# Places as distances on ScalarE, a compare with zero on VectorE, and moving columns in sets of four tokens

## The chip, the cores and the metric

One NeuronCore of a Trainium2 chip runs the whole program in one launch. The metric is the device time in microseconds of one execution. Five engines work side by side and are named as in the profile: PE (TensorE, with its weight loads as PEld), DVE (VectorE), ACT (ScalarE), POOL (GpSimd) and SP (SyncE, which issues DMAs here). They wait for each other through semaphores.

## The reference

The input is 2048 tokens of 256 features. Two blocks are added to it: attention with an adaptive norm and eight experts of which two are used per token; then a second gated mixture of experts, whose output goes through a layer with product keys. Only this last layer is touched by the change:

```
q = (x_norm @ wq).reshape(B, T, 8, 2, 128)
sim = einsum('bthpd,hkpd->pbthk', q, keys)          # 64 keys per half
s1, i1 = top_k(sim[0], 16);  s2, i2 = top_k(sim[1], 16)
all_scores = s1[..., :, None] + s2[..., None, :]    # 256 pairs, the 16 best are kept
final_idx = i1 * 64 + i2 of the 16 best             # one of 4096 experts
hidden = gelu(x_norm . expert_down[final_idx]) * relu(final_scores)
out = sum(hidden * expert_up[final_idx])
```

So each token picks 8 heads x 16 = 128 experts with a weight each.

## The kernel before, in words

The kernel gathers nothing in this layer. For a tile of 128 tokens it computes the hidden value of all 4096 experts (`hidden`, L1573), applies gelu (L1628), multiplies by a matrix G of 4096 weights per token that is zero where an expert was not picked (`weigh`, L1692), and multiplies by `expert_up` (`outputs`, L1558). There are 16 tiles (`NT`), and each is worked in 8 steps (`NS`) of 16 tokens (`SUB`), 128 steps in all.

G is built by sums on PE. An expert's index is split in a low place (0 to 127) and a high place (0 to 31, `NC`). For one token, 128 picks lie on the partitions. `lo` is a 128 x 128 matrix of ones where a pick's low place equals the column, `hi` is a 128 x 32 one for the high place, and `hw` is `hi` times the pick's weight, in three bf16 parts that add up to the f32 weight. The product of `lo` (stationary) and a part of `hw` (moving, 32 columns) is the token's G, so a token takes three matmuls and a step 48 (L1593), each with its own weight load.

DVE selects the top 16 of the scores (`select_dve`) for one and two tiles ahead, and `advance` works a counted number of its pieces off after each step (the quotas are written out by hand). Each tile's picks are turned on PE (L1582) from tokens on partitions to picks on partitions, and ACT copies them out of PSUM (`turn_over`, L1644 and L1645). `rest_parts_dve` (L1524 to L1535) splits the weights in three parts.

The order of a step k on each engine is written out in the loops:

- ACT: `place` for step k + 2 (L1637), which copies the low places of 16 tokens, each repeated 128 times, into `placed`, a buffer of which there is one; then gelu of the next tile's part k; at k = 5 the turn-over; at k = 2 and 3 a copy of scores (L1396).
- DVE: `weigh` of step k (L1692); then `spread` for step k + 2: `hi` (L1678), `lo` (L1681, after ACT's `lo_places`), `hw` (L1684); then pieces of the selection (L1408 to L1517).
- PE: half of the step's 48 sums, 8 outputs of the tile before, the other half, 16 matmuls of the next tile's hidden values; at k = 5 the turn; at k = 2 and 3 the scores (L1387).

`lo`, `hi` and `hw` have two buffers, by the step's parity. ACT's next `place` waits for `lo_made` of the step before, since `placed` is single. In memory `hw` is laid out as (part, high place, token), so a token's 32 moving columns are 16 bf16 elements, 32 bytes, apart. In the last tile there is no next tile: PE has only sums and outputs there, DVE no selection, and 64 outputs of the last tile follow at the very end.

Of the kernel before, what the change touches and what calls it, by code (L numbers as in the profile page):

```python
# [8 lines left out]
BF16 = mybir.dt.bfloat16  # L9
# [3 lines left out]
ALU = mybir.AluOpType  # L13
ACT = mybir.ActivationFunctionType
# [17 lines left out]
REG = 4096  # L32
NA = 4
NG = TOK // 512
NC, G2, SUB = PE_N // P, 2 * P, 16
GROUPS = TOK // G2
SPLIT = 4
PART = PE_N // SPLIT
# [32 lines left out]
def memory(nc, root):  # L71
# [122 lines left out]
    m.up = carve(NC, D)  # L194
    m.wkey = carve(KD, 2 * PH * PKEYS)
    m.xnT = carve(KD, TOK)
    m.placed = carve(P * SUB // 2).bitcast(BF16).rearrange("p (t a) -> p t a", t=SUB)
    m.iota_hi = m.iotag[:, :, :].rearrange("p j e -> p (j e)")[:, 0:NC * SUB // 2].bitcast(BF16).rearrange("p (a t) -> p a t", t=SUB)
    m.iota_lo = m.iotap[:, 0:P // 2].bitcast(BF16)
    attf = m.att[:, :, :].rearrange("p n d -> p (n d)")  # L200
    m.lo, m.hi, m.hw = [], [], []
    for n in range(2):
        o = n * 2048
        m.lo.append(attf[:, o:o + 1024].bitcast(BF16).rearrange("p (t a) -> p t a", t=SUB))
        m.hi.append(attf[:, o + 1024:o + 1280].bitcast(BF16).rearrange("p (a t) -> p a t", t=SUB))
        m.hw.append(attf[:, o + 1280:o + 2048].bitcast(BF16).rearrange("p (m a t) -> p m a t", m=3, t=SUB))
    m.sims, m.rest = [m.ht[0][:, :], m.tokens4[:, :]], m.ht[1][:, :]
    s0, s1 = m.hs[0][:, :], m.hs[1][:, :]
    m.top = s0[:, 0:256]
# [16 lines left out]
    m.prod2 = m.rest.bitcast(BF16).rearrange("p (m n) -> p m n", m=16)  # L226
    m.jh = lk[:, 2048:2176]
    m.bh = lk[:, 2176:2304]
    m.turn = [m.xg[0][:, n * P:(n + 1) * P].bitcast(BF16).rearrange("p (a n) -> p a n", a=2) for n in range(2)]
    m.wpart = [m.xg[1 + n][:, 0:P * 3 // 2].bitcast(BF16).rearrange("p (a n) -> p a n", a=3) for n in range(2)]  # L230
    m.wres = s0[:, 768:1024].rearrange("p (a n) -> p a n", a=2)
    m.sum8 = m.ybias_f[:, 0:512].bitcast(BF16).rearrange("p (m n) -> p m n", m=8)
    return m
# [1135 lines left out]

def iotax_pool(e, m, s):  # L1370
    e.wait_ge(s["y1_done"], GT)
    e.iota(m.iota_hi, [[1, NC], [0, SUB]], base=0, channel_multiplier=0, allow_small_or_imprecise_dtypes=True)
    e.iota(m.iota_lo, [[1, P]], base=0, channel_multiplier=0, allow_small_or_imprecise_dtypes=True).then_inc(s["iotax_ready"], 1)


# [171 lines left out]
def keyed_pe(e, m, s):  # L1547
    banks = m.banks

    def outputs(i, q):  # L1550
        if q == 0:
            e.wait_ge(s["weighed_hid"], NS * (i + 1))
            if i == 0:
                e.wait_ge(s["ld_up"], 16 * SPLIT)
            if i > 1:
                e.wait_ge(s["out_added"], i - 1)
        for c in range(CQ * q, CQ * (q + 1)):
            x = e.matmul(banks[:, B_OUT + i % 2, 0:D], m.hid[:, c, i % 2 * P:(i % 2 + 1) * P], m.up[:, c, :],  # L1558
                         start=(c == 0), stop=(c == NC - 1))
        x.then_inc(s[f"out{i % 2}_done"], 1)  # L1560

    def hidden(i, q):
        k = NQ * i + q
        b = B_HID + k % 2
        if k == 0:
            e.wait_ge(s["ld_down"], 16 * SPLIT)
            e.wait_ge(s["wkey_copied"], 4)
            e.wait_ge(s["xn_ready"], NT)
        if k > 1:
            e.wait_ge(s["gelu_done"], k - 1)  # L1570
        for h in range(CQ):
# [12 lines left out]

    def spread(i, k, tokens):
        n, step = k % 2, NS * i + k
        if tokens[0] == 0:
            e.wait_ge(s["hot_ready"], step + 1)
            if step > 1:
                e.wait_ge(s["weighed_hid"], step - 1)  # L1590
        for t in tokens:
            for part in range(3):
                x = e.matmul(banks[:, B_G + n, t * NC:(t + 1) * NC], m.lo[n][:, t, :], m.hw[n][:, part, :, t],  # L1593
                             start=(part == 0), stop=(part == 2))
        if t == SUB - 1:
            x.then_inc(s["g_done"], 1)

    for q in range(NQ):
        hidden(0, q)
    turn_over(0)  # L1600
    for i in range(NT):
        for k in range(NS):
            spread(i, k, range(0, SUB // 2))
            if i > 0:
                outputs(i - 1, k)
            spread(i, k, range(SUB // 2, SUB))
            if i + 1 < NT:
                hidden(i + 1, k)
                if k == TURN_AT:
                    turn_over(i + 1)  # L1610
            if i + 2 < NT and k in SIMILAR_AT:
                similar_pe(e, m, s, i + 2, SIMILAR_AT.index(k))
    for q in range(NQ):
        outputs(NT - 1, q)


def keyed_act(e, m, s):
    banks = m.banks

    def gelu(i, q):  # L1620
        k, slot = NQ * i + q, slice(i % 2 * P, (i % 2 + 1) * P)
        e.wait_ge(s["hid_done"], k + 1)
        if i > 1:
            e.wait_ge(s[f"out{i % 2}_done"], NQ * (i // 2 - 1) + q + 1)
        elif k == 0:

            e.wait_ge(s["mixed"], 2 * NT)
        e.activation(m.hid[:, CQ * q:CQ * (q + 1), slot], banks[:, B_HID + k % 2, :].rearrange("p (c t) -> p c t", c=CQ),  # L1628
                     ACT.Gelu).then_inc(s["gelu_done"], 1)

    def place(i, k):

        step = NS * i + k
        e.wait_ge(s["turn_copied"], i + 1)
        if step > 0:
            e.wait_ge(s["lo_made"], step)
        e.copy(m.placed, bcast(m.turn[i % 2][:, 1, k * SUB:(k + 1) * SUB], "p (t o) -> p t o", [P, SUB, P], o=1)  # L1637
               ).then_inc(s["lo_places"], 1)

    def turn_over(i):  # L1640
        e.wait_ge(s["packs_turned"], i + 1)
        if i > 1:
            e.wait_ge(s["weighed_hid"], NS * (i - 1))
        e.copy(m.wpart[i % 2][:, 0, :], banks[:, B_TR, 0:P])  # L1644
        e.copy(m.turn[i % 2].rearrange("p a n -> p (a n)"), banks[:, B_TR, P:3 * P]).then_inc(s["turn_copied"], 1)  # L1645

    for q in range(NQ):
        gelu(0, q)
    turn_over(0)
    place(0, 0)  # L1650
    place(0, 1)
    for i in range(NT):
        for k in range(NS):
            if k + 2 < NS:
                place(i, k + 2)
            elif i + 1 < NT:
                place(i + 1, k + 2 - NS)
            if i + 1 < NT:
                gelu(i + 1, k)
                if k == TURN_AT:  # L1660
                    turn_over(i + 1)
            if i + 2 < NT and k in SIMILAR_AT:
                similar_act(e, m, s, i + 2, SIMILAR_AT.index(k))


def keyed_dve(e, m, s, own, selections):
    banks = m.banks

    def spread(i, k):
# [17 lines left out]

    def weigh(i, k):
# [157 lines left out]
```

## Time and profile before

| | us |
|---|---|
| median of 3 runs (lowest, highest) | 1939.61 (1937.8, 1942.62) |
| the profiled execution | 1945.54 |
| its span | 1944.3 |
| busy: PE, DVE, ACT, POOL | 1734.6, 1284.6, 649.6, 140.6 |
| L1637, the copies of places on ACT, 128 | 242.8 |
| L1681, the compares of low places on DVE, 128 | 156.3 |
| L1684, the weighted copies on DVE, 128 | 122.2 |
| L1593, the sums on PE, 6144 | 407.6 |

The profile shows one execution. Its time is a little longer than its span and above the median of the three runs, so differences are worked out against the profiled execution and then carried over to the median. Busy times of matmuls are the sum of their durations less overlap; back-to-back matmuls overlap in part, so their spacing has to be taken from the timeline, where a row gives the start of a run of equal instructions, the time from the first start to the last end, and their number. The keyed stage described above begins about 1000 us into the span.

### The profile page before, as it was taken

What the parts mean: (1) busy time and instruction counts of PE and PEld (TensorE: products, weight loads), DVE (VectorE), ACT (ScalarE), POOL (GpSimd) and SP (SyncE); (2) the same over time, 40 slices, a digit from 0 to 9 for tenths busy, and PEclk for the clock granted to TensorE, in tenths of its full rate; (3) what the DMA queues carried; (4) which work ended last, traced back from release to release, by engine and by line L of the source; (5) the groups of instructions that cost most, each with busy time, mean ns of one, the idle gap of its engine ahead of it and who ended that gap; (6) DMA issues with size and microseconds to landing.
All of it is one profiled execution on the core that took longest, in us unless ns stands there. A gap on an engine that the chain in (4) does not pass through costs nothing.

```text
span 1944.3 us, 41256 instructions
## 1 busy us (share of the span) xinstructions
PE 1734.6 (89%) x15248; PEld 1538.6 (79%) x15248; DVE 1284.6 (66%) x5267; ACT 649.6 (33%) x1562; POOL 140.6 (7%) x167
## 2 busy tenths in 40 slices
PE   7876779999963999998458999999999999999999
PEld 3444569999953999998247888888889888888988
DVE  5994521111125232332599999999999999999973
ACT  4884123332331111111333333333333333333331
POOL 0000011111051111110500000000000000000000
PEclk9996579999965999999767999999999999999989
DMA  6000355555455677775520000000000000000000
GB/s 213 12 1 12 100 181 187 197 179 180 168 177 188 196 246 253 256 258 183 183 80 1 2 4 4 5 2 4 4 5 4 4 1 4 4 4 4 5 4 6
DMA packets 91004, 171.33 MB, mean 88 GB/s; under 512 B 7989, under 2 KB 43701, under 8 KB 90422
## 3 DMA queue, kind: packets, MB, share of 16 engines
q1 hardware_dynamic: 83990, 150.07, 23.0%
q0 software_dynamic: 6816, 18.62, 3.2%
q8 instruction: 124, 2.03, 0.4%
q14 instruction: 74, 0.61, 0.1%
HBM read 152.15 MB, written 16.52 MB: 87 GB/s over the span
## 4 chain that ended last, share of the span: by engine, by line
PE 47%; DVE 38%; issue 2%; DMA 2%; POOL 1%; ACT 1%; DVEq 0%; POOLq 0%
PE banks L1140 11%; PE banks L888 7%; PE banks L872 7%; PE banks L1593 5%; DVE att L1681 5%; PE banks L1558 4%; DVE att L1684 4%; PE banks L1165 3%; DVE hs L1426 3%; PE banks L1573 3%; DVE weights L1692 3%; DVE hs L1421 2%; DVE hs L1413 2%; DVE ybias L1471 2%; DVE weights L1467 2%
## 5 line engine op out<-in xcount | busy, mean ns | idle before, releaser
L1593 PEld LDWEIGHTS banks<-att 128*128 128x128 bf16 x6144 | 387.5, 116 | 46.3 <-issue 17.9
L1593 PE MATMUL banks<-att 128*128 128x32 bf16 x6144 | 407.6, 239 | 9.7 <-DVE att L1684 9.6
L1637 ACT COPY weights<-xg 128x2048 bf16<-128x2048 bf16 x128 | 242.8, 1897 | 376.9 <-DVE att L1681 376.9
L1573 PE MATMUL banks<-weights 128*128 128x128 f32 x2048 | 268.7, 288 | 0.8 <-ACT weights L1307 0.8
L1558 PE MATMUL banks<-weights 128*128 128x256 f32 x1024 | 260.5, 401 | 9.3 <-DVE weights L1692 9.3
L1573 PEld LDWEIGHTS banks<-weights 128*128 128x128 f32 x2048 | 252.2, 201 | 1.2 <-issue 1.2
L1558 PEld LDWEIGHTS banks<-weights 128*128 128x128 f32 x1024 | 193.6, 199 | 33.5 <-DVE weights L1692 11.1
L1681 DVE TENSOR_TENSOR att<-weights,iotap 128x2048 bf16<-128x2048 bf16 x128 | 156.3, 1221 | 1.0 <-ACT weights L1637 1.0
L940 ACT ACTIVATE ht<-banks,bcol 128x128 f32<-128x128 f32 x312 | 88.9, 368 | 186.1 <-PE banks L888 186.0
L888 PEld LDWEIGHTS banks<-tokens,weights 128*128 128x128 f32 x1248 | 147.8, 195 | 3.7 <-DVE tokens L907 1.0
L888 PE MATMUL banks<-tokens,weights 128*128 128x128 f32 x1248 | 148.3, 278 | 1.1 <-DVE tokens L907 0.6
L1140 PEld LDWEIGHTS banks<-ht,weights 128*128 128x128 f32 x1248 | 145.7, 192 | 2.0
L1140 PE MATMUL banks<-ht,weights 128*128 128x128 f32 x1248 | 145.8, 276 | 0.0
L872 PE MATMUL banks<-weights,ht 128*128 x624 | 141.0, 380 | 0.0
L1226 ACT ACTIVATE ht<-banks,bcol 128x128 f32<-128x128 f32 x156 | 44.5, 368 | 272.3 <-PE banks L1140 265.8
L1628 ACT ACTIVATE weights<-banks 128x512 f32<-128x512 f32 x128 | 76.2, 595 | 176.6 <-PE banks L1573 176.6
L872 PEld LDWEIGHTS banks<-weights,ht 128*128 128x128 f32 x624 | 115.8, 191 | 13.9
L838 POOL DMA_INDIRECT xg<-rows_in,inverse x78 | 73.8, 947 | 720.1 <-DVE inverse L807 280.6
L1212 DVE TENSOR_SCALAR ht<-banks,bcol 128x128 f32<-128x128 f32 x156 | 43.9, 344 | 118.7 <-PE banks L1140 118.7
L1684 DVE TENSOR_TENSOR att<-att,xg 128x1536 bf16<-128x1536 bf16 x128 | 122.2, 955 | 0.0
L1692 DVE TENSOR_TENSOR weights<-weights,banks 128x512 f32<-128x512 f32 x128 | 86.9, 679 | 29.4 <-PE banks L1593 29.4
L914 DVE TENSOR_TENSOR ys<-banks,ybias 128x256 f32<-128x256 f32 x39 | 16.6, 425 | 125.6 <-PE banks L872 125.6
(243 smaller groups left out, 2229.1 us busy)
## 6 DMA issues: line engine op xcount, KB each, us to landing
weights<-in_w1T SPq DMA_DIRECT2D x39, 1024.0 KB, 5.0
weights<-in_W SPq DMA_DIRECT2D x39, 1024.0 KB, 6.5
weights<-in_W SPq DMA_DIRECT2D x47, 512.0 KB, 3.9
rows_out<-ys SPq DMA_DIRECT2D x78, 128.0 KB, 1.7
weights<-in_w2T SPq DMA_DIRECT2D x8, 1024.0 KB, 11.2
weights<-in_downT SPq DMA_DIRECT2D x4, 1024.0 KB, 5.6
weights<-in_up SPq DMA_DIRECT2D x4, 1024.0 KB, 9.4
weights<-in_xT SPq DMA_DIRECT2D x4, 512.0 KB, 4.4
```

Source lines behind the costliest of these rows:

```text
L872: q = e.matmul(banks[:, by, 0:D], m.ht[j % 2][:, c * P:(c + 1) * P], m.weights[:, bass.ds(x * REG + 2048 + c * D, D)], start=(c == 0), sto ...
L888: q = e.matmul(banks[:, B_H + 2 * (j % 2) + half, (c % 4) * P:(c % 4 + 1) * P], w[:, k, c * P:(c + 1) * P], m.xnt[:, j % 2, k, :], start=( ...
L940: q = e.activation(m.ht[n][:, c * P:(c + 1) * P], banks[:, B_H + 2 * n + c // 4, (c % 4) * P:(c % 4 + 1) * P], ACT.Gelu, bias=m.bcol[:, n, ...
L1140: q = e.matmul(banks[:, bank, c * P:(c + 1) * P], w[:, k, c * P:(c + 1) * P], src(k), start=(k == 0), stop=(k == chunks - 1))
L1558: x = e.matmul(banks[:, B_OUT + i % 2, 0:D], m.hid[:, c, i % 2 * P:(i % 2 + 1) * P], m.up[:, c, :], start=(c == 0), stop=(c == NC - 1))
L1573: x = e.matmul(banks[:, b, h * P:(h + 1) * P], m.downT[:, c, (CQ * q + h) * P:(CQ * q + h + 1) * P], m.xnT[:, c, i * P:(i + 1) * P], start ...
L1593: x = e.matmul(banks[:, B_G + n, t * NC:(t + 1) * NC], m.lo[n][:, t, :], m.hw[n][:, part, :, t], start=(part == 0), stop=(part == 2))
L1628: e.activation(m.hid[:, CQ * q:CQ * (q + 1), slot], banks[:, B_HID + k % 2, :].rearrange("p (c t) -> p c t", c=CQ), ACT.Gelu).then_inc(s[" ...
L1637: e.copy(m.placed, bcast(m.turn[i % 2][:, 1, k * SUB:(k + 1) * SUB], "p (t o) -> p t o", [P, SUB, P], o=1)).then_inc(s["lo_places"], 1)
L1681: e.tensor_tensor(m.lo[n], m.placed, bcast(m.iota_lo, "p (o a) -> p o a", [P, SUB, P], o=1), ALU.is_equal).then_inc(s["lo_made"], 1)
L1684: e.tensor_tensor(m.hw[n], bcast(m.hi[n], "p (o a) t -> p o a t", [P, 3, NC, SUB], o=1), bcast(m.wpart[i % 2][:, :, cols], "p m (o t) -> p ...
L1692: e.tensor_tensor(m.hid[:, :, t0:t0 + SUB], m.hid[:, :, t0:t0 + SUB], banks[:, B_G + k % 2, :].rearrange("p (t c) -> p c t", c=NC), ALU.mu ...
```

## The change

ACT no longer copies places. It writes, for each of the 16 tokens of a step, the column number minus the token's low place (a distance) as a bf16 row of 128: one ACTIVATE (Identity) on `iota_lo` with the negated place as a bias per partition. DVE then compares all 2048 distances with the constant zero in one TENSOR_SCALAR where it compared places with a broadcast iota in a TENSOR_TENSOR. The waits between ACT and DVE are the same, and the buffer (`offs`) is single as before. The turn-over of a tile writes the negated low places in f32 (`lo_off`) beside the high places in bf16, three ACT instructions instead of two.

`hi`, `hw` and the iota are laid out in sets of four tokens: (set, high place, token in the set). A token's 32 moving columns then lie 4 elements, 8 bytes, apart. The broadcast operands of L1678 and L1684 run over 4 adjacent elements where they ran over 16. The weights' parts are laid out by step.

```diff
-NC, G2, SUB = PE_N // P, 2 * P, 16
+NC, G2, SUB, SET = PE_N // P, 2 * P, 16, 4
...
-                x = e.matmul(banks[:, B_G + n, t * NC:(t + 1) * NC], m.lo[n][:, t, :], m.hw[n][:, part, :, t],
+                x = e.matmul(banks[:, B_G + n, t * NC:(t + 1) * NC], m.lo[n][:, t, :],
+                             m.hw[n][:, part].rearrange("p (g c t) -> p g c t", c=NC, t=SET)[:, t // SET, :, t % SET],
                              start=(part == 0), stop=(part == 2))
...
-        if step > 0:
+        if step == 0:
+            e.wait_ge(s["iotax_ready"], 1)
+        else:
             e.wait_ge(s["lo_made"], step)
-        e.copy(m.placed, bcast(m.turn[i % 2][:, 1, k * SUB:(k + 1) * SUB], "p (t o) -> p t o", [P, SUB, P], o=1)
-               ).then_inc(s["lo_places"], 1)
+        for t in range(SUB):
+            x = e.activation(m.offs[:, t, :], m.iota_lo, ACT.Identity, bias=m.lo_off[i % 2][:, k * SUB + t:k * SUB + t + 1])
+        x.then_inc(s["lo_places"], 1)
...
-        e.copy(m.wpart[i % 2][:, 0, :], banks[:, B_TR, 0:P])
-        e.copy(m.turn[i % 2].rearrange("p a n -> p (a n)"), banks[:, B_TR, P:3 * P]).then_inc(s["turn_copied"], 1)
+        e.copy(m.wpart[i % 2][:, :, 0, :], banks[:, B_TR, 0:P].rearrange("p (k t) -> p k t", t=SUB))
+        e.copy(m.hi_place[i % 2], banks[:, B_TR, P:2 * P])
+        e.mul(m.lo_off[i % 2], banks[:, B_TR, 2 * P:3 * P], -1.0).then_inc(s["turn_copied"], 1)
...
-        e.tensor_tensor(m.hi[n], m.iota_hi, bcast(m.turn[i % 2][:, 0, cols], "p (o t) -> p o t", [P, NC, SUB], o=1),
+        e.tensor_tensor(m.hi[n].rearrange("p g (c t) -> p g c t", t=SET),
+                        bcast(m.iota_hi, "p (o c t) -> p o c t", [P, SUB // SET, NC, SET], o=1, t=SET),
+                        bcast(m.hi_place[i % 2][:, cols], "p (g o t) -> p g o t", [P, SUB // SET, NC, SET], o=1, t=SET),
                         ALU.is_equal).then_inc(*own.up())
         e.wait_ge(s["lo_places"], step + 1)
-        e.tensor_tensor(m.lo[n], m.placed, bcast(m.iota_lo, "p (o a) -> p o a", [P, SUB, P], o=1), ALU.is_equal
-                        ).then_inc(s["lo_made"], 1)
+        e.tensor_scalar(m.lo[n], m.offs, 0.0, None, ALU.is_equal).then_inc(s["lo_made"], 1)
         e.wait_ge(own.sem, own.n)
-        e.tensor_tensor(m.hw[n], bcast(m.hi[n], "p (o a) t -> p o a t", [P, 3, NC, SUB], o=1),
-                        bcast(m.wpart[i % 2][:, :, cols], "p m (o t) -> p m o t", [P, 3, NC, SUB], o=1), ALU.mult
+        e.tensor_tensor(m.hw[n].rearrange("p m (g c t) -> p m g c t", c=NC, t=SET),
+                        bcast(m.hi[n].rearrange("p g n -> p (g n)"), "p (o n) -> p o n", [P, 3, NC * SUB], o=1),
+                        bcast(m.wpart[i % 2][:, k], "p m (g o t) -> p m g o t", [P, 3, SUB // SET, NC, SET], o=1, t=SET), ALU.mult
                         ).then_inc(s["hot_ready"], 1)
```

## Rows read from the trace of the kernel before

**Rows 1.** The page, busy us, share of the span and instructions.

```profile
PE 1734.6 (89%) x15248; PEld 1538.6 (79%) x15248; DVE 1284.6 (66%) x5267; ACT 649.6 (33%) x1562; POOL 140.6 (7%) x167
```

**Rows 2.** Windows of tiles 1, 0 and 14: length, busy by engine, clock.

```profile
core 0: us, PE busy (x) PEld busy (x) DVE busy (x) ACT busy (x) POOL busy (x), PEclk, DMA share, GB/s
1128.35:1186.13 57.78, 56.16 (x589) 51.26 (x588) 57.40 (x263) 21.25 (x20) 0.00 (x0) 1.00 0.01 4
1014.75:1070.90 56.15, 44.93 (x482) 42.44 (x483) 51.61 (x207) 20.63 (x19) 0.00 (x0) 0.73 0.01 1
1823.75:1882.46 58.71, 56.14 (x583) 52.74 (x581) 53.91 (x231) 20.08 (x19) 0.00 (x0) 0.91 0.01 4
```

**Rows 3.** Timeline of one tile: start, us, engine, line, operation, idle before.

```profile
1441.05 1.23 DVE L1681 TENSOR_TENSOR att<-weights,iotap 128x2048 bf16<-128x2048 bf16 x1
1447.85 1.23 DVE L1681 TENSOR_TENSOR att<-weights,iotap 128x2048 bf16<-128x2048 bf16 x1
1464.09 1.22 DVE L1681 TENSOR_TENSOR att<-weights,iotap 128x2048 bf16<-128x2048 bf16 x1
...
1465.40 1.90 ACT L1637 COPY weights<-xg 128x2048 bf16<-128x2048 bf16 x1 [4.73 <-DVE att L1681]
...
1467.81 1.22 DVE L1681 TENSOR_TENSOR att<-weights,iotap 128x2048 bf16<-128x2048 bf16 x1
```

**Rows 4.** The page, groups: busy, mean ns, idle before, releaser.

```profile
L1637 ACT COPY weights<-xg 128x2048 bf16<-128x2048 bf16 x128 | 242.8, 1897 | 376.9 <-DVE att L1681 376.9
L1681 DVE TENSOR_TENSOR att<-weights,iotap 128x2048 bf16<-128x2048 bf16 x128 | 156.3, 1221 | 1.0 <-ACT weights L1637 1.0
L1684 DVE TENSOR_TENSOR att<-att,xg 128x1536 bf16<-128x1536 bf16 x128 | 122.2, 955 | 0.0
```

**Rows 5.** Lines L1501 and L1467: minimum, median and maximum ns.

```profile
L1501 DVE TENSOR_SCALAR hs<-hs x16: 186/195/197, 997.6 to 1865.4; 128x128 bf16<-128x128 bf16 x16
L1467 DVE TENSOR_TENSOR weights<-ybias,thr x32: 1216/1226/1239, 991.4 to 1865.5; 128x2048 bf16<-128x2048 bf16 x32
```

**Rows 6.** ACT: timeline of biased activations; groups of copies and a table load.

```profile
61.08 0.34 ACT L568 ACTIVATE weights<-weights,nmx 128x64 f32<-128x64 f32 x1
61.32 0.19 ACT L568 ACTIVATION_READ_ACCUMULATOR weights<-weights,nmx 128x1 f32 x1
...
275.39 1.14 ACT L940 ACTIVATE ht<-banks,bcol 128x128 f32<-128x128 f32 x4 [4.40 <-PE banks L888]
...
L1396 ACT COPY ht<-banks 128x512 f32<-128x512 f32 x16 | 9.4, 585 | 14.9 <-PE banks L1387 14.9
L1079 ACT COPY tokens<-banks 128x256 f32<-128x256 f32 x16 | 6.0, 373 | 19.3 <-PE banks L1055 19.3
L1628 ACT ACT_TABLE_LOAD x1 | 1.3, 1283 | 0.0
```

**Rows 7.** Timeline: bf16 matmuls in a row; ACT's second place and DVE's compare.

```profile
247.98 1.25 PE L821 MATMUL banks<-ht,hs 128*128 128x39 bf16 x32 [7.95 <-DVE ht L805]
...
1016.06 1.90 ACT L1637 COPY weights<-xg 128x2048 bf16<-128x2048 bf16 x1 [3.63 <-DVE att L1681]
...
1017.99 1.23 DVE L1681 TENSOR_TENSOR att<-weights,iotap 128x2048 bf16<-128x2048 bf16 x1 [0.81 <-ACT weights L1637]
...
1467.40 1.60 PE L1593 MATMUL banks<-att 128*128 128x32 bf16 x24
```

**Rows 8.** Timeline of the end: tile 14's last steps and the last tile.

```profile
1880.35 0.69 DVE L1692 TENSOR_TENSOR weights<-weights,banks 128x512 f32<-128x512 f32 x1 [4.42 <-PE banks L1593]
...
1882.46 1.22 DVE L1681 TENSOR_TENSOR att<-weights,iotap 128x2048 bf16<-128x2048 bf16 x1
...
1910.34 3.04 PE L1593 MATMUL banks<-att 128*128 128x32 bf16 x48
...
1915.00 3.04 PE L1593 MATMUL banks<-att 128*128 128x32 bf16 x48
...
1917.58 1.22 DVE L1681 TENSOR_TENSOR att<-weights,iotap 128x2048 bf16<-128x2048 bf16 x1
...
1927.98 14.08 PE L1558 MATMUL banks<-weights 128*128 128x256 f32 x64 [0.78 <-DVE weights L1692]
```

More of the change, by code:

```diff
@@ L196, in memory @@
     m.xnT = carve(KD, TOK)
-    m.placed = carve(P * SUB // 2).bitcast(BF16).rearrange("p (t a) -> p t a", t=SUB)
-    m.iota_hi = m.iotag[:, :, :].rearrange("p j e -> p (j e)")[:, 0:NC * SUB // 2].bitcast(BF16).rearrange("p (a t) -> p a t", t=SUB)
+    m.offs = carve(P * SUB // 2).bitcast(BF16).rearrange("p (t a) -> p t a", t=SUB)
+    m.iota_hi = m.iotag[:, :, :].rearrange("p j e -> p (j e)")[:, 0:NC * SET // 2].bitcast(BF16)
     m.iota_lo = m.iotap[:, 0:P // 2].bitcast(BF16)
@@ L204, in memory @@
         m.lo.append(attf[:, o:o + 1024].bitcast(BF16).rearrange("p (t a) -> p t a", t=SUB))
-        m.hi.append(attf[:, o + 1024:o + 1280].bitcast(BF16).rearrange("p (a t) -> p a t", t=SUB))
-        m.hw.append(attf[:, o + 1280:o + 2048].bitcast(BF16).rearrange("p (m a t) -> p m a t", m=3, t=SUB))
+        m.hi.append(attf[:, o + 1024:o + 1280].bitcast(BF16).rearrange("p (g n) -> p g n", g=SUB // SET))
+        m.hw.append(attf[:, o + 1280:o + 2048].bitcast(BF16).rearrange("p (m n) -> p m n", m=3))
     m.sims, m.rest = [m.ht[0][:, :], m.tokens4[:, :]], m.ht[1][:, :]
@@ L228, in memory @@
     m.bh = lk[:, 2176:2304]
-    m.turn = [m.xg[0][:, n * P:(n + 1) * P].bitcast(BF16).rearrange("p (a n) -> p a n", a=2) for n in range(2)]
-    m.wpart = [m.xg[1 + n][:, 0:P * 3 // 2].bitcast(BF16).rearrange("p (a n) -> p a n", a=3) for n in range(2)]
+    m.hi_place = [m.xg[0][:, n * P // 2:(n + 1) * P // 2].bitcast(BF16) for n in range(2)]
+    m.lo_off = [m.xg[0][:, P:2 * P], m.iotag[:, :, :].rearrange("p j e -> p (j e)")[:, P:2 * P]]
+    m.wpart = [m.xg[1 + n][:, 0:P * 3 // 2].bitcast(BF16).rearrange("p (k m t) -> p k m t", m=3, t=SUB) for n in range(2)]
     m.wres = s0[:, 768:1024].rearrange("p (a n) -> p a n", a=2)
@@ L1371, in iotax_pool @@
     e.wait_ge(s["y1_done"], GT)
-    e.iota(m.iota_hi, [[1, NC], [0, SUB]], base=0, channel_multiplier=0, allow_small_or_imprecise_dtypes=True)
+    e.iota(m.iota_hi, [[1, NC], [0, SET]], base=0, channel_multiplier=0, allow_small_or_imprecise_dtypes=True)
     e.iota(m.iota_lo, [[1, P]], base=0, channel_multiplier=0, allow_small_or_imprecise_dtypes=True).then_inc(s["iotax_ready"], 1)
@@ L1522, in rest_parts_dve @@
     wpart = m.wpart[i % 2]
+    by_step = lambda a: a.rearrange("p (k t) -> p k t", t=SUB)
     e.wait_ge(s["turn_copied"], i + 1)
-    e.tensor_tensor(m.wres[:, 0, :], m.banks[:, B_TR, 0:P], wpart[:, 0, :], ALU.subtract).then_inc(s["rest_taken"], 1)
+    e.tensor_tensor(by_step(m.wres[:, 0, :]), by_step(m.banks[:, B_TR, 0:P]), wpart[:, :, 0, :], ALU.subtract).then_inc(s["rest_taken"], 1)
     yield
     e.wait_ge(s["rest_taken"], i + 1)
-    e.tensor_copy(wpart[:, 1, :], m.wres[:, 0, :]).then_inc(*own.up())
+    e.tensor_copy(wpart[:, :, 1, :], by_step(m.wres[:, 0, :])).then_inc(*own.up())
     made = own.n
@@ L1530, in rest_parts_dve @@
     e.wait_ge(own.sem, made)
-    e.tensor_tensor(m.wres[:, 1, :], m.wres[:, 0, :], wpart[:, 1, :], ALU.subtract).then_inc(*own.up())
+    e.tensor_tensor(by_step(m.wres[:, 1, :]), by_step(m.wres[:, 0, :]), wpart[:, :, 1, :], ALU.subtract).then_inc(*own.up())
     made = own.n
@@ L1534, in rest_parts_dve @@
     e.wait_ge(own.sem, made)
-    e.tensor_copy(wpart[:, 2, :], m.wres[:, 1, :]).then_inc(s["kept"], 1)
+    e.tensor_copy(wpart[:, :, 2, :], by_step(m.wres[:, 1, :])).then_inc(s["kept"], 1)
 def advance(work, n):
```

## The prediction

> **What bounds the kernel now.** I read the page's busy shares first, then windows over tiles of the keyed stage, then the groups by line and the timeline there. Over the whole span PE is busy 89%, DVE 66% and ACT 33% [rows 1], an average over stages with different limits. A window on one tile of the keyed stage, which fills the span's last 930 us, says more, the first row of [rows 2]: in 57.78 us DVE is busy 57.40, PE 56.16 and ACT 21.25, at a granted clock of 1.00. DVE has no hole, and PE has almost none. The step is the unit (8 per tile, 128 in all): the eight from the compare of low places (L1681) of one tile to that of the next take 57.78 us. In a tile seven of them are 6.80 to 9.11 long, depending on how much of the next tile's selection DVE works off in them; one is short, 3.72 us, because hardly any selection is left there [rows 3] (starts at 1441.05 and 1447.85 for the shortest of the long ones, 1464.09 and 1467.81 for the short one). DVE sets this pace: ACT's copy of places (L1637) waits 376.9 us in all for L1681, and L1681 waits 1.0 us in all for ACT [rows 4]. At the end it is different: once no selection is left, DVE waits 4.42 us for PE before one weighing (L1692), and in the last tile PE runs 48 sums and 8 outputs in 4.66 us per step without a pause [rows 8].
>
> **The change part by part.**
>
> *1. DVE's compare of low places.* Removed per step: one TENSOR_TENSOR of 2048 bf16, 1.22 us. Added: one TENSOR_SCALAR of 2048 bf16 against zero. DVE's two-operand rate comes from two rows: 1.220 us for 2048 and 0.955 for 1536 [rows 4] differ by 0.265 over 512 elements, 0.52 ns each, with 0.16 fixed. At that rate 128 elements would take 0.22; the bf16 TENSOR_SCALAR of L1501 takes 0.195 [rows 5], and 0.16 + 128 x 0.26 ns is 0.193, so the one-operand form runs at twice the rate. For 2048 elements: 0.16 + 0.53 = 0.69 us, 0.53 us less per step. Bounds: 0.53 (no fixed part) and 1.22 (the old price, if this form runs no faster); I take 0.69, since L1501 is the same kind of operation on the same type.
>
> *2. ACT's places become distances.* Removed per step: one copy of 2048 columns, 1.90 us [rows 4]. Added: 16 ACTIVATEs of 128 columns, each with a bias read per partition. Two rows bound one. From PSUM with such a bias, four of 128 columns last 1.14 us together, 0.37 each (0.37 + 3 x 0.26) [rows 6]: 16 would take 0.37 + 15 x 0.25 = 4.1 us. From SBUF with a bias, 64 columns last 0.34 and the next instruction starts 0.24 behind [rows 6]; 64 more columns cost 0.053, as 585 against 373 ns for 512 and 256 columns is 0.83 ns a column [rows 6]. That is 0.29 from start to start, and 15 x 0.29 + 0.39 = 4.75 us. Without any overlap it would be 16 x 0.39 = 6.2. I take 4.75: its row has the same source and the same kind of bias. ACT as a whole has the room: 21.25 + 8 x 2.85 = 44 of 57.8 us. But the buffer of distances is single: the next step's 16 may begin only when DVE has compared the last ones, and DVE's next compare waits for the sixteenth. So no step can be shorter than 4.75 + 0.69 + 0.09 + 0.03 = 5.56 us (the two hand-overs: L1681 ends at 1465.31 and ACT starts at 1465.40; ACT ends at 1017.96 and L1681 starts at 1017.99 [rows 3, 7]). Behind DVE's waiting compare stand the weighted copy (L1684), the rest of the selection and the next weighing; PE waits for the first and last of these. This is the cover that goes: 5.56 is above the short step's 3.72 and above the last tile's 4.66.
>
> The Trainium skill (VectorE: DVE Perf Modes, the section on the TRN2 errata) speaks against this part: a fixed extra latency is paid per instruction when the source is in SBUF, so large tiles are better than many small ones, and it gives (224 + columns) cycles of 1.2 GHz for ScalarE, 0.293 us for 128 columns. By it, an estimate, 16 would take 4.7 us where one copy takes 1.90; the trace agrees, with 0.24 us behind a start for 64 columns.
>
> *3. The sums' moving columns.* 6144 matmuls read 32 columns that lie 32 bytes apart; they will lie 8 bytes apart. Now 24 of them last 1.60 us, the last of them 0.24 as each does, so they are (1.60 - 0.24)/23 = 59 ns apart [rows 7]. The bf16 matmuls of L821 read 39 columns side by side, weights of the same shape loaded for each, and 32 of them last 1.25 us: 0.20 for one, 34 ns apart [rows 7]. Bounds: 59 (8 bytes are no better) and 34. I take 34: 48 x 0.026 = 1.25 us of PE per step, 10 per tile, leaving PE about 46 of 56 us busy. In the steady tiles this is worth nothing beside DVE, which is the bound anyway; it counts only where PE is last.
>
> Here the Trainium skill (Advanced Engine Details and Errata, Memory Cachelines) has a rule: SBUF is read in 16-byte lines, and at least two accesses must fall in a line to hide its latency. Columns 32 bytes apart give one per line, 8 bytes apart two, so it expects the full rate, as the 34 ns. Were 8 bytes no better, the sum would lose only the tail's share.
>
> *4. Sets of four.* `hi` (L1678) and `hw` (L1684) keep their 512 and 1536 elements, but their broadcast operands now run in pieces of 4 elements instead of 16. The nearest row has pieces of 8: L1467, 2048 elements, 1.226 us [rows 5], as fast as L1681. I take no change. Bounds: 0, and the one-element rate, 1.04 ns, which adds 0.27 and 0.80 us per step. The rest of the weights' parts (L1524 to L1535) and the turn-over keep their elements, in one small ACT instruction more per tile: nothing, since ACT has idle time there.
>
> **The sum.** A steady tile: seven steps lose 0.53, the short one grows from 3.72 to 5.56: -3.71 + 1.84 = -1.87. Of these there are 13 (tiles 1 to 13): -24.3. Tile 0: ACT's first two places take 4.75 instead of 1.90. The first compare comes 0.6 later. The next two steps, 3.24 now (the window of tile 0 in rows 2 starts with the first compare, at 1014.75; the second starts at 1017.99 [rows 7]), become 5.56, and one later step of 4.4 too; five lose 0.53: +0.6 + 4.6 + 1.2 - 2.7 = +3.7. Tile 14: as a steady one, but its eighth step holds the 4.42 us that DVE waits for PE [rows 8]; with PE 1.25 us a step faster it shrinks from 8.6 to 5.6: -4.3 for the tile. Last tile: seven steps, 35.1 us from L1681 at 1882.46 to 1917.58 [rows 8], become 7 x 5.56 = 38.9: +3.8. After the last compare: 10.4 us until the last 64 outputs start (1917.58 to 1927.98), since PE is two steps behind. Then it is caught up: 0.69 + 0.87 + 0.1, one step of PE of 3.4 (48 x 0.034 and 8 outputs), weighing and hand-overs 0.8: 5.9, so -4.5. Together -24.3 + 3.7 - 4.3 + 3.8 - 4.5 = -25.6. PE will idle more, and where it idled in tile 0 (busy 44.9 of 56.2) the granted clock was 0.73, against 1.00 in a steady tile [rows 2]. The steady tiles have slack for that; the last 20 us of PE alone do not: at tile 14's clock of 0.91 [rows 2] they cost 2 more. -23.6. The profiled execution took 1945.5 us (span 1944.3), so it would take 1921.9; it lay 5.9 over the median of 1939.6, which the same 23.6 bring to **1916 us**.
>
> **The rivals.**
> A. ACT cheaper: 4.1 us per step as from PSUM. The shortest step is 4.9: the short one costs 1.2 instead of 1.84 in each of 15 tiles (-10), the ten steps at the two ends 0.65 less each (-6.5): 1900. For it: the rows of 0.25. Against: SBUF is the source here.
> B. The single buffer decides everywhere (the one that ends slower). If 16 activations took 6.2 us, no step were under 7.0. Two steps of a tile (8.9 and 9.1 now, 8.4 and 8.6 then) lie well above that, the others at it: 6 x 7.05 + 17.0 = 59.3, +1.5 x 14; tile 0 +5, the last tile 7 x (7.0 - 4.66) = 16, less 4.5: +37, 1977. It decides from about 5.5 us for the sixteen, where the short step and the last tile eat the 0.53. For it: one buffer, ACT in order behind gelu. Against: every run of activations in the trace overlaps.
> C. Pieces of four cost DVE its double rate: +1.07 - 0.53 per step on the bound engine, 104 steps: +56, 1996. For it: no row has pieces of 4. Against: pieces of 8 cost nothing.
> D. The compare with zero is no faster: 1.22. The floor is 6.1, the short step costs 2.4 in 14 tiles, no step pays, and the two ends add 12: +34 + 12, 1986. Against: L1501.
> E. The clock. With PE 80% busy as in tile 0, a granted clock under 46/56 = 0.82 in every tile makes PE the bound: at 0.73, 63 us per tile, +5 x 14 = 2010. Against: tile 0's holes are long (a step of 15.4 us), the new ones at most 3.
> F. ACT's new function asks for a table beside gelu's, twice per step, at 1.28 us each (the load in rows 6): +2.57 per step on ACT's loop, floor 8.1: 2035. Against: the other plain functions of the trace loaded none.
> G. The columns 8 bytes apart bring nothing: steady tiles as forecast, the end 6 us later: 1922. This lies in my case.
>
> **How the numbers follow.** The forecast 0.58 (1907 to 1930, from 4.5 to 5.2 us for the sixteen and G), A 0.12, B 0.06 and 0.07 more for a weaker form of it near 5.5 us that ends at no change, C 0.07, D 0.03, E 0.05, F 0.02. A measurement tells 0.3% from no change, 5.8 us: 1934 to 1945. Faster 0.70, same 0.07, slower 0.23. The range leaves out 0.2, most of it C to F: 1897 to 1950.
>
> **What would show it.** L1681's line as TENSOR_SCALAR at 0.69 us; 16 ACTIVATEs 0.29 apart, and a wait of DVE for them of about 1.9 us once per tile and in each step of the last; L1593 34 ns apart; PE busy some 46 of 56 us per tile; L1678 and L1684 at 0.42 and 0.955. I am wrong if ACT's sixteen pass 5.5 us, if L1684 lengthens, or if the clock falls below 0.82 in the middle tiles.

## The result and the profile after

The changed kernel takes 1914.4 us (median of 4 runs, 1912.76 to 1915.91) against 1941.1 for the kernel before on the same chip: a ratio of 0.9864, 95% interval 0.9845 to 0.9883. That is 26.7 us less; forecast were 23.6 less and 1916. Its profiled execution has a span of 1911.5 us, 32.8 under the profiled one of before: 27.9 of them lie behind the first compare of low places (929.5 us to the end before, 901.6 now), 4.9 ahead of it. The page, busy shares and groups (busy, mean ns, idle before, releaser), answers to [rows 1, 4]:

```profile
PE 1599.1 (84%) x15248; PEld 1389.1 (73%) x15248; DVE 1215.9 (64%) x5267; ACT 1008.9 (53%) x3498; POOL 140.7 (7%) x167
...
L1643 ACT ACTIVATE weights<-iotap,iotag 128x128 bf16<-128x128 bf16 x1024 | 306.1, 387 | 84.7 <-DVE att L1690 84.4
...
L1595 PE MATMUL banks<-att 128*128 128x32 bf16 x6144 | 237.0, 197 | 39.9 <-DVE att L1692 39.8
...
L1690 DVE TENSOR_SCALAR att<-weights 128x2048 bf16<-128x2048 bf16 x128 | 88.0, 688 | 68.0 <-ACT weights L1643 68.0
...
L1692 DVE TENSOR_TENSOR att<-att,xg 128x1536 bf16<-128x1536 bf16 x128 | 121.7, 951 | 0.0
```

The compare fell from 1.221 to 0.688 us, the weighted copy stayed (0.955, 0.951), and the compare's idle time rose from 1.0 to 68.0 us in all, every bit of it behind ACT. The line numbers moved: L1690 is the compare (L1681 before), L1643 ACT's distances (L1637), L1595 the sums (L1593), L1692 the weighted copy (L1684), L1701 the weighing (L1692), L1560 the outputs (L1558).

Windows of a steady tile, of tile 0, of tile 14 and of what follows the last tile's first compare, answers to [rows 2] (the steady tile there and here is the third, tile 2 if the first is 0):

```profile
core 0: us, PE busy (x) PEld busy (x) DVE busy (x) ACT busy (x) POOL busy (x), PEclk, DMA share, GB/s
1124.66:1180.57 55.91, 47.58 (x578) 41.45 (x577) 53.21 (x263) 43.65 (x141) 0.00 (x0) 0.91 0.01 4
1009.90:1069.07 59.17, 35.57 (x515) 31.95 (x516) 47.32 (x207) 43.08 (x140) 0.00 (x0) 0.78 0.01 2
1795.59:1850.12 54.53, 46.00 (x593) 41.91 (x589) 49.71 (x232) 42.26 (x139) 0.00 (x0) 0.94 0.01 4
1850.12:1911.50 61.38, 48.11 (x532) 41.52 (x528) 21.38 (x35) 34.39 (x114) 0.00 (x0) 0.92 0.02 8
```

A steady tile takes 55.91 us where it took 57.78: DVE now has 2.7 us of holes in it, PE 8.3, and the granted clock fell from 1.00 to 0.91. PE is busy 47.58 us there, where some 46 were forecast. The short step shows the new wait (timeline, us from the span's start; answers to the last rows of [rows 3]):

```profile
1503.28 0.68 DVE L1690 TENSOR_SCALAR att<-weights 128x2048 bf16<-128x2048 bf16 x1
1504.06 4.78 ACT L1643 ACTIVATE weights<-iotap,xg 128x128 bf16<-128x128 bf16 x16 [1.33 <-DVE att L1690]
...
1508.88 0.69 DVE L1690 TENSOR_SCALAR att<-weights 128x2048 bf16<-128x2048 bf16 x1 [2.33 <-ACT weights L1643]
```

This is the loop: compare, 0.10 us, sixteen activations in 4.78, 0.04, compare. ACT sat idle for 1.33 us ahead of its sixteen and DVE for 2.33 ahead of the second compare; only the one buffer ties them. It makes 5.60 us between the compares. In the last tile every step is as long (timeline; answers to [rows 8]):

```profile
1861.32 0.69 DVE L1690 TENSOR_SCALAR att<-weights 128x2048 bf16<-128x2048 bf16 x1 [2.78 <-ACT weights L1643]
1862.11 4.78 ACT L1643 ACTIVATE weights<-iotap,iotag 128x128 bf16<-128x128 bf16 x16 [0.82 <-DVE att L1690]
1866.92 0.69 DVE L1690 TENSOR_SCALAR att<-weights 128x2048 bf16<-128x2048 bf16 x1 [3.11 <-ACT weights L1643]
...
1889.33 0.69 DVE L1690 TENSOR_SCALAR att<-weights 128x2048 bf16<-128x2048 bf16 x1 [3.11 <-ACT weights L1643]
...
1895.23 14.08 PE L1560 MATMUL banks<-weights 128*128 128x256 f32 x64 [0.78 <-DVE weights L1701]
```

### The profile page after: what moved, and what is told of

It reads as the page before. It is cut to its first block, busy times and chain, and to the rows that moved or that the text cites. A ratio compares the mean times of both kernels' runs of the same rounds, so it can differ in the third digit from the quotient of the medians.

```text
span 1911.5 us, 43193 instructions
## 1 busy us (share of the span) xinstructions
PE 1599.1 (84%) x15248; PEld 1389.1 (73%) x15248; DVE 1215.9 (64%) x5267; ACT 1008.9 (53%) x3498; POOL 140.7 (7%) x167
## 4 chain that ended last, share of the span: by engine, by line
DVE 43%; PE 35%; ACT 7%; issue 2%; DMA 2%; POOL 1%; DVEq 0%; ACTq 0%; POOLq 0%
PE banks L1141 11%; PE banks L889 7%; PE banks L873 7%; ACT weights L1643 7%; DVE att L1692 5%; DVE att L1690 4%; DVE hs L1427 4%; DVE hs L1414 4%; PE banks L1166 4%; DVE weights L1701 3%; DVE ht L1417 2%; DVE hs L1422 2%; DVE hs L1409 2%; DVE ybias L1472 2%; DVE att L1685 2%
## 5 line engine op out<-in xcount | busy, mean ns | idle before, releaser
L1643 ACT ACTIVATE weights<-iotap,xg 128x128 bf16<-128x128 bf16 x1024 | 306.1, 387 | 88.0 <-DVE att L1690 87.7
L1643 ACT ACTIVATE weights<-iotap,iotag 128x128 bf16<-128x128 bf16 x1024 | 306.1, 387 | 84.7 <-DVE att L1690 84.4
L1560 PE MATMUL banks<-weights 128*128 128x256 f32 x1024 | 290.2, 434 | 59.3 <-DVE weights L1701 59.3
L1595 PEld LDWEIGHTS banks<-att 128*128 128x128 bf16 x6144 | 228.0, 102 | 84.0 <-DVE att L1692 47.0
L1560 PEld LDWEIGHTS banks<-weights 128*128 128x128 f32 x1024 | 209.9, 215 | 90.4 <-DVE weights L1701 61.2
L1595 PE MATMUL banks<-att 128*128 128x32 bf16 x6144 | 237.0, 197 | 39.9 <-DVE att L1692 39.8
L1575 PEld LDWEIGHTS banks<-weights 128*128 128x128 f32 x2048 | 248.2, 198 | 1.2 <-issue 1.2
L1690 DVE TENSOR_SCALAR att<-weights 128x2048 bf16<-128x2048 bf16 x128 | 88.0, 688 | 68.0 <-ACT weights L1643 68.0
L1692 DVE TENSOR_TENSOR att<-att,xg 128x1536 bf16<-128x1536 bf16 x128 | 121.7, 951 | 0.0
L1701 DVE TENSOR_TENSOR weights<-weights,banks 128x512 f32<-128x512 f32 x128 | 86.3, 674 | 3.0 <-PE banks L1595 3.0
```

Source lines behind the costliest of these rows:

```text
L1643: x = e.activation(m.offs[:, t, :], m.iota_lo, ACT.Identity, bias=m.lo_off[i % 2][:, k * SUB + t:k * SUB + t + 1])
L1690: e.tensor_scalar(m.lo[n], m.offs, 0.0, None, ALU.is_equal).then_inc(s["lo_made"], 1)
L1692: e.tensor_tensor(m.hw[n].rearrange("p m (g c t) -> p m g c t", c=NC, t=SET), bcast(m.hi[n].rearrange("p g n -> p (g n)"), "p (o n) -> p o ...
L1701: e.tensor_tensor(m.hid[:, :, t0:t0 + SUB], m.hid[:, :, t0:t0 + SUB], banks[:, B_G + k % 2, :].rearrange("p (t c) -> p c t", c=NC), ALU.mu ...
```

## The experiments

The theory to be tested: DVE sets tiles 1 to 13, the loop over the single buffer sets every step that would be shorter than 5.6 us, and PE's speed counts at the end only. The rivals: PE and DVE were both the bound, so that each part's gain adds to the other's; or ACT is too slow for another reason than the loop. All times are medians of 4 runs; each group of four ran with the kernel before on the same chip (1943.1 in the first group, 1940.5 in the second, 1941.9 beside the last kernel), and ratios are to it. In the first group they lie a little below the quotient of the medians; two of its seven runs of the kernel before took 1949.7 and 1952.1 us. The stretch ahead of the first compare, nearly the same work in all kernels, ended between 1007.7 and 1014.8 us in the traces. So differences of a few us are read from the traces, from the first compare on. Each edit is shown against the changed kernel.

### Each part alone

The columns alone, `e1_columns_only` (the layout in sets of four as in the change):

```diff
-        for t in range(SUB):
-            x = e.activation(m.offs[:, t, :], m.iota_lo, ACT.Identity, bias=...)
-        x.then_inc(s["lo_places"], 1)
+        e.copy(m.offs, bcast(m.lo_place[i % 2][:, k * SUB:(k + 1) * SUB], "p (t o) -> p t o", [P, SUB, P], o=1)
+               ).then_inc(s["lo_places"], 1)
...
-        e.tensor_scalar(m.lo[n], m.offs, 0.0, None, ALU.is_equal).then_inc(s["lo_made"], 1)
+        e.tensor_tensor(m.lo[n], m.offs, bcast(m.iota_lo, "p (o a) -> p o a", [P, SUB, P], o=1), ALU.is_equal
+                        ).then_inc(s["lo_made"], 1)
```

> Only the layout in sets of four: ACT copies the places in one instruction and DVE compares them with the iota in a TENSOR_TENSOR, as in the kernel before. Theory 1 (DVE sets the pace of tiles 1 to 13, PE only that of the end): L1681's kind at 1.22 us, sums 32 ns apart, steady tiles stay at 57.8 us and no longer stretch to 58.2 where the granted clock is halved, tile 14 loses about 3, the last tile's steps shrink from 4.66 to 3.4, the part behind the last compare by 4.5: 13 to 20 us less than before, 1921 to 1928. Theory 2 (PE and DVE were both the bound, and PE's relief of 10 us per tile frees the steady tiles too): tiles well under 57.8, 1900 or less. Theory 3 (the distances bring all, the columns nothing): 1941.

Measured: 1919.4 us, ratio 0.9866 (0.9833 to 0.9899). The window of a steady tile:

```profile
1122.25:1180.01 57.76, 49.15 (x594) 42.76 (x591) 57.38 (x263) 20.89 (x21) 0.00 (x0) 0.94 0.01 4
```

PE's busy time fell from 56.16 to 49.15 us and the tile did not get shorter: DVE is busy 57.38 of 57.76 as before. Theory 2 falls. But 23.7 us less is more than I expected (13 to 20). In the traces it is 21.6 from the first compare on, and the table below shows where; what I had not counted is tile 0, 3.3 us shorter, where two steps became shorter (4.36 and 6.43 us before, 3.77 each now).

The distances alone, `e2_distances_only`:

```diff
-NC, G2, SUB, SET = PE_N // P, 2 * P, 16, 4
+NC, G2, SUB, SET = PE_N // P, 2 * P, 16, 16
```

(The second half of the negated places moves to another tile, to make room.)

> Only the distances and the compare with zero: SET is 16, so a token's columns lie 32 bytes apart again; the second half of the negated places is kept in another tile. Theory 1: sums 60 ns apart, PE some 55.5 of 56 us busy in a tile; tiles stay at 55.9 or slip a little where the clock is halved; the last tile's steps stay at 5.6 (above PE's 4.66); behind the last compare 1.3 us more. 2 to 12 us over the changed kernel: 1916 to 1926. Theory 2 (PE's relief made the tile shorter): tiles back near 57, 1930 or more.

Measured: 1919.4 us, ratio 0.9863 (0.9828 to 0.9898). The window of a steady tile:

```profile
1128.27:1184.18 55.91, 55.91 (x594) 51.35 (x592) 53.30 (x264) 43.94 (x141) 0.00 (x0) 1.00 0.02 4
```

The tile takes 55.91 us with PE at its limit (55.91 busy at clock 1.00) exactly as it does in the changed kernel with PE idle 8.3 us. So a faster PE is worth nothing there.

By the medians each part alone brings 23.7 us and both bring 26.7; the three ratios (0.9866, 0.9863, 0.9864) can't be told apart. The traces can: from the first compare on, the columns alone bring 21.6 us, the distances alone 24.3 and both 27.9. The stretches of the keyed stage, from the starts of the compares in each trace, show where the other 18 us of the sum are lost (us; "steady" is tiles 1 to 13, "seven steps" those of the last tile, "behind" the time from the last compare to the 64 outputs):

| kernel | tile 0 | steady | tile 14 | seven steps | behind |
|---|---|---|---|---|---|
| before | 56.2 | 752.9 | 58.7 | 35.1 | 10.4 |
| columns alone | 52.9 | 750.7 | 55.3 | 26.2 | 6.5 |
| distances alone | 59.2 | 726.7 | 54.6 | 39.2 | 9.3 |
| both (the change) | 59.2 | 726.5 | 54.5 | 39.2 | 5.9 |
| both, two buffers | 53.0 | 695.3 | 51.6 | 33.7 | 6.3 |

The columns pay in tile 0, tile 14 and the last tile (-3.3, -3.4, -8.9) and behind it (-3.9). Beside the distances the first three vanish and only the last stays (9.3 to 5.9): in the steps where PE's speed counted, the loop over the buffer is now longer, 5.6 us in the last tile where PE alone would need 3.34. Tile 14 shows more. The distances alone shorten it as much as both parts do, with PE as slow as before: DVE's wait for PE ahead of the last weighing there, 4.42 us before, is 0.47 (timeline, `e2_distances_only`).

```profile
1850.19 0.69 DVE L1701 TENSOR_TENSOR weights<-weights,banks 128x512 f32<-128x512 f32 x1 [0.47 <-PE banks L1595]
```

Two things differ there. The short step ahead of that weighing had become 5.6 us long, in which PE can catch up. And in the profiled execution of before, PE had run at half clock (1.2 GHz) just ahead of it, a granted 0.50 from 1866.56 to 1875.09, where `e2_distances_only` kept 1.00 all through the tile (timeline, kernel before; [rows 8] show the wait of 4.42 us at 1880.35):

```profile
1866.56 3.75 PE L1558 MATMUL banks<-weights 128*128 128x256 f32 x8
...
1870.10 1.62 PE L1593 MATMUL banks<-att 128*128 128x32 bf16 x24
...
1871.55 3.75 PE L1573 MATMUL banks<-weights 128*128 128x128 f32 x16
```

Eight outputs take 1.96 us at full clock and sixteen matmuls of the hidden values 2.02, so this stretch cost PE 3.5 us. No run separates the two.

### The loop over the single buffer

`e3_two_buffers` gives the distances two buffers in turn:

```diff
-        else:
-            e.wait_ge(s["lo_made"], step)
+        elif step > 1:
+            e.wait_ge(s["lo_made"], step - 1)
-            x = e.activation(m.offs[:, t, :], m.iota_lo, ACT.Identity, bias=...)
+            x = e.activation(m.offs[step % 2][:, t, :], m.iota_lo, ACT.Identity, bias=...)
...
-        e.tensor_scalar(m.lo[n], m.offs, 0.0, None, ALU.is_equal).then_inc(s["lo_made"], 1)
+        e.tensor_scalar(m.lo[n], m.offs[n], 0.0, None, ALU.is_equal).then_inc(s["lo_made"], 1)
```

> The changed kernel with two buffers of distances in turn (the second lies where the routing tables were), so that ACT may write the next step's distances while DVE compares this one's. Theory 1 (the wait in the short step and the last tile's 5.6 us are the loop over the single buffer): the short step falls from 5.59 to 3.2, a tile from 55.9 to 53.6, the last tile's steps from 5.6 to 4.8 (ACT's sixteen alone), tile 0 gains 5: 35 to 42 us under the changed kernel, 1872 to 1879. Rival (ACT is simply too slow there, its gelu and copies in between): short step stays above 5, gain under 10 us.

Measured: 1868.4 us, ratio 0.9604 (0.9572 to 0.9637). DVE's compares around a short step, and ACT in the last tile (timeline):

```profile
1482.02 0.69 DVE L1690 TENSOR_SCALAR att<-weights 128x2048 bf16<-128x2048 bf16 x1
1485.21 0.69 DVE L1690 TENSOR_SCALAR att<-scratch 128x2048 bf16<-128x2048 bf16 x1
...
1826.35 4.77 ACT L1643 ACTIVATE weights<-iotap,iotag 128x128 bf16<-128x128 bf16 x16
1831.03 4.77 ACT L1643 ACTIVATE scratch<-iotap,iotag 128x128 bf16<-128x128 bf16 x16
```

The compares are 3.19 us apart and the wait is gone; in the last tile ACT runs its sixteens without a pause, 4.68 from start to start. That is 46 us under the changed kernel for the same work (45.5 in the traces from the first compare on): a second buffer is worth more than the change itself.

`e8_half_the_distances` keeps the single buffer and halves ACT's part of the loop; it leaves out the distances of eight tokens in each step, so its output is not the layer's:

```diff
-        for t in range(SUB):
+        for t in range(SUB if step == 0 else SUB // 2):
```

> The changed kernel with the single buffer, but after step 0 ACT writes distances for 8 of the 16 tokens only (the other 8 rows keep old ones, which changes G). Theory 1: the loop over the single buffer is 2.43 + 0.69 + 0.08 = 3.2 us, so the short step falls to 3.2 and a tile to 53.5, as with two buffers, and the last tile's steps to PE's 3.34: 1860 to 1864. Rival (two buffers helped because ACT may run further ahead, not because the loop got shorter): short step above 4, 1890 or more.

Measured: 1857.6 us, ratio 0.9571 (0.9552 to 0.9591). ACT's eight take 2.44 us, the compares of a short step lie 3.26 apart, a tile takes 53.55 us and the last tile's later steps 3.26 to 3.30, where 3.34 was expected. So it is the length of the loop, not how far ACT may run ahead. (This kernel halves ACT's work as well; the one with two buffers keeps all of it.) It came out a little under my range, in tile 0 (49.8 us) above all.

`e4_copies_where_short` keeps everything but uses the one copy and the old compare where a step is short:

```diff
+def copied(i, k):
+    return i == NT - 1 or k == NS - 1
...
+        if copied(i, k):
+            e.copy(m.offs, bcast(m.lo_place[i % 2][:, k * SUB:(k + 1) * SUB], "p (t o) -> p t o", [P, SUB, P], o=1)
+                   ).then_inc(s["lo_places"], 1)
+            return
```

> The changed kernel, single buffer, but the step that is short in each tile (the eighth, k = 7) and all steps of the last tile use the one copy and the TENSOR_TENSOR of the kernel before; the turn-over keeps the bf16 places as well. Theory 1: the short step 3.7 us, a tile 54.1, the last tile's steps 3.4: 33 to 40 us under the changed kernel, 1874 to 1881. Rival as for the two buffers: ACT is late for other reasons, gain under 10.

Measured: 1875.1 us, ratio 0.9636 (0.9601 to 0.967), 39 us under the changed kernel. Steady tiles take 54.05 us, the last tile's steps 3.34. Which form is better is a question of the step: 0.53 us saved on DVE where DVE is full, 2.9 us lost on ACT where ACT is awaited.

`e5_two_buffers_copied_end` has two buffers, and copies in the last tile only:

> Two buffers of distances, and in the last tile the one copy and the TENSOR_TENSOR of the kernel before. Theory 1 (ACT's sixteen set the two-buffer kernel's last steps at 4.67 us, PE could do 3.34): the last tile's seven steps go from 34.2 to about 25, the rest stays (tiles 53.5, short step 3.19): 8 to 10 us under the kernel with two buffers, about 1860. Rival (the end is bound by something common to both, the weighing or the outputs): 1868.

Measured: 1862.3 us, ratio 0.9593 (0.9574 to 0.9611). By the medians, taken beside different runs of the kernel before, that is 6 us under the kernel with two buffers alone (0.9604), but the intervals overlap. The traces decide it: from the first compare on 856.1 us became 848.6, and nearly all of it is in the last tile's seven steps, 33.7 to 26.2 us, at 3.34 each in the end. This is theory 1, with the size a little under my 8 to 10.

### The distance of the moving columns

`SET` is changed: 8 in `e6_columns_16_bytes` (where half of the negated places moves as in `e2_distances_only`), 2 in `e7_columns_4_bytes`.

> The changed kernel with sets of eight tokens: a token's moving columns lie 16 bytes apart. If the price depends on two columns sharing a 16-byte piece of SBUF, the sums fall back to 60 ns apart, as at 32 bytes, and the kernel to about 1919. If it grows with the distance, they lie near 40 ns and the time at 1914 to 1917. If any distance below 32 bytes is free, 32 ns and 1914.

> The changed kernel with sets of two tokens: moving columns 4 bytes apart, broadcast operands of hi and hw in pieces of two elements. If 8 bytes is already the full rate, the sums stay 32 ns apart, the weight loads being the floor. If DVE keeps its double rate down to pieces of two (4 bytes), L1685's kind stays at 0.42 us and L1692's at 0.95: 1914. If pieces of two break it, they grow to 0.69 and 1.76, about 1.07 us more per step on DVE: 2020 or more.

Measured: 1920.6 us (0.9889, 0.9871 to 0.9908) for 16 bytes and 1913.5 (0.9853, 0.9835 to 0.9872) for 4. The sums in a row, 24 of them (timeline), with columns 32 bytes apart in [rows 7]; first the changed kernel (8 bytes):

```profile
1470.55 0.96 PE L1595 MATMUL banks<-att 128*128 128x32 bf16 x24
1473.70 0.93 PE L1595 MATMUL banks<-att 128*128 128x32 bf16 x24
```

Then 16 bytes:

```profile
1467.70 1.60 PE L1595 MATMUL banks<-att 128*128 128x32 bf16 x24
1470.98 1.60 PE L1595 MATMUL banks<-att 128*128 128x32 bf16 x24
```

And 4 bytes, with the page's groups of its DVE operations:

```profile
1480.30 0.75 PE L1595 MATMUL banks<-att 128*128 128x32 bf16 x24
...
L1690 DVE TENSOR_SCALAR att<-weights 128x2048 bf16<-128x2048 bf16 x128 | 87.8, 686 | 67.9 <-ACT weights L1643 67.9
L1692 DVE TENSOR_TENSOR att<-att,xg 128x1536 bf16<-128x1536 bf16 x128 | 121.5, 949 | 0.0
```

With the duration of one (0.239 at 32 bytes and 0.238 at 16, 0.197 at 8, 0.177 at 4) taken off, (1.60 - 0.24)/23 is 59 ns from sum to sum at 32 and at 16 bytes, (0.93 - 0.20)/23 is 32 at 8 bytes and (0.75 - 0.18)/23 is 25 at 4. It is a step between 16 and 8 bytes. That is where two columns begin to share 16 bytes, as the Trainium skill's rule on cachelines has it (Advanced Engine Details and Errata, Memory Cachelines). But a third and a fourth column in the same 16 bytes still brought 7 ns more, so two were not yet the full rate here. DVE's weighted copy is as fast with pieces of two elements (949 ns) as with 16 (955).

### The best of them

`e9_all_with_4_bytes` is the kernel with two buffers and the copied end, with `SET` 2:

> Two buffers, copies in the last tile, and sets of two tokens (columns 4 bytes apart, where the sums lay 25 ns apart instead of 32). Theory 1: the steady tiles stay at 53.5, since DVE sets them; the last tile's steps, PE's alone, lose 48 x 7 ns: 3.34 to 3.0, eight steps; 2 to 4 us under the same kernel with columns 8 bytes apart, about 1859. Rival (PE's slack in the steady tiles is used up somewhere and its speed still counts): tiles under 53.4 and over 5 us less.

Measured: 1860.2 us (1858.73 to 1861.49), ratio 0.9581 (0.9565 to 0.9597). It beats both kernels, and is 2 us under the one with 8 bytes, which the medians can't tell from it for sure. In the traces it is 2.4 us from the first compare on, 1.7 of them in the last tile's seven steps (26.2 to 24.5). Steady tiles are unchanged at 53.5 us: DVE is busy 53.1 of them.

## Why the prediction was right, and which terms missed

- **The compare**: forecast 0.69 us, measured 0.688. The row of 128 elements (L1501) was enough to tell the rate.
- **ACT's sixteen**: forecast 4.75 us, measured 4.78, 0.387 each, 0.29 apart. The rows from PSUM (0.25, rival A) would have misled; the row with an SBUF source gave the price. The ACT instructions of the page rose by 1936, which is 16 for 1 in 128 steps and one more per tile, so no table load came with them (rival F).
- **The floor of a step**: forecast 5.56, measured 5.59 to 5.60. A steady tile lost 1.87 us, as forecast to the hundredth. The experiments with two buffers and with half the distances show that this floor is the loop over the buffer; rivals B and D (a longer loop) needed durations that did not come.
- **Sets of four**: forecast no change, measured 0.951 against 0.955 and 0.418 against 0.421 (medians). Rival C is gone, even for pieces of two.
- **The columns**: forecast 34 ns, measured 32, and worth nothing in the steady tiles (e1, e2). Rival G's 6 us at the end are 3.6 us in the traces of e2 and the change (905.2 and 901.6 from the first compare on), 3.4 of them behind the last compare; the medians differ by 5.0.
- **Tile 0, tile 14, last tile, behind it**: forecast +3.7 (with the 0.6 ahead of the first compare), -4.3, +3.8, -4.5; measured +3.0 and, from the first turn-over to the first compare, 4.78 to 5.45 us, +0.7; -4.2, +4.1, -4.5. For tile 14 the size was right by luck in part, as the cause was not the one needed: I put it down to a PE that is 1.25 us a step faster, but with sums as slow as before (e2) the tile loses 4.2 us too. The wait of 4.42 us that the term rests on came behind a stretch at half clock that cost PE 3.5 us; how much of the 4.2 is that stretch, and how much the longer short step, stays open. The columns are 3.4 of the 4.5 us behind the last compare.
- **The clock** is the step that failed. I added 2 us for a PE that idles more and runs slower at the end. The clock did fall, to between 0.91 and 0.97 in the steady tiles and 0.92 in the window that begins with the last tile's first compare (0.97 before). It cost nothing, because the low stretches fell where there was slack. Here is that window in two, the seven steps and what follows them:

```profile
1850.12:1889.33 39.21, 29.68 (x391) 25.64 (x388) 17.78 (x30) 34.39 (x114) 0.00 (x0) 0.87 0.02 5
1889.33:1911.53 22.20, 18.43 (x145) 15.88 (x143) 3.60 (x6) 0.00 (x0) 0.00 (x0) 1.00 0.04 13
```

  A step of the last tile is 5.60 us of ACT and DVE, and PE's 3.34 have room in it; the last 22.2 us, where PE has no slack, ran at 1.00. In the kernel with 16 bytes a low stretch did reach the 64 last outputs, and they took 15.77 us in place of 14.08:

```profile
1902.77 15.77 PE L1560 MATMUL banks<-weights 128*128 128x256 f32 x64 [0.78 <-DVE weights L1701]
```

  So the price was sized about right, 1.7 us, and whether it is paid hangs on where the low stretch falls, which the prediction could not know. Rival E (below 0.82) did not come; tile 0 had 0.78, where PE was busy 35.6 of 59.2 us.
- **A term I left out**: five of the 13 steady tiles of before, with a granted clock of 0.97, took 58.1 to 58.3 us instead of 57.8, 2.0 us in all. PE ran at half clock for a while in them and had little slack: in the tile shown here eight outputs took 3.60 us where they took 1.96 elsewhere. A window and a timeline row of the kernel before show it, and then a window of the columns alone, where PE has slack:

```profile
1591.87:1650.13 58.26, 57.55 (x591) 52.22 (x589) 57.49 (x263) 21.24 (x21) 0.00 (x0) 0.97 0.01 4
```

```profile
1642.96 3.60 PE L1558 MATMUL banks<-weights 128*128 128x256 f32 x8
```

```profile
1295.56:1353.34 57.78, 49.31 (x594) 43.25 (x591) 57.40 (x264) 20.89 (x21) 0.00 (x0) 0.91 0.01 4
```

  At a lower clock the tile of the columns alone is shorter. In the 13 tiles the change brought -26.3 us where 13 x 1.87 is -24.3.

With these two, 2 us for the clock and 2 for the tiles, the forecast of -23.6 becomes -27.6; the traces have -27.2 from the first turn-over on (+0.7 + 3.0 - 26.3 - 4.2 + 4.1 - 4.5), and the medians say -26.7.

- **DVE's wait for ACT** was forecast at 1.9 us per tile and is 2.33. I had set the floor against the old short step of 3.72; the compare itself is 0.53 shorter, so without the wait the step would be 3.19, as it is with two buffers, and the wait is the difference to that. The step's length, on which the sum rests, was not touched by this.

## What to carry to other kernels

When work moves from the engine that is full to one that idles, look at the loop through their buffer and not at the idle engine's busy share: ACT was busy 37% of a steady tile before and 78% after, and yet sets steps in it. Work out the shortest step each such loop allows, and compare it with every step, the short ones above all; where it is longer, a second buffer or the old form in these steps alone gives the rest (46 and 39 us here, where the change itself gave 27). And two gains that are shown by themselves needn't add: 21.6 and 24.3 us made 27.9 in the traces. The columns' gain lay partly where the distances had put a new bound, and tile 14 became shorter with either part alone.

## What the runs showed of the hardware

- Moving columns of 2 bytes, 32 per matmul with a weight load each, came 59 ns apart at 32 and at 16 bytes between columns, 32 at 8 and 25 at 4. I had expected nothing below 8 bytes.
- DVE's bf16 TENSOR_TENSOR with a broadcast operand of 2 adjacent elements took 949 ns for 1536, as with 16 (955).
- At half clock eight f32 outputs of 256 columns took 3.75 us instead of 1.96, but 24 sums of 32 columns, 32 bytes apart, 1.62 instead of 1.60.
- A granted clock of 0.91 in place of 1.00 made no tile longer where PE had 8 us of slack in 56; a clock of 0.97 had cost 0.3 to 0.5 us in five tiles where it had 1.6, and a low stretch in the 64 last outputs cost 1.7 us (15.77 against 14.08).
